# A two-layer graph network on eight cores: another plan for loading, converting and counting the adjacency blocks

**Profiler page.** The page is one execution under the profiler, slowest core; times in us unless marked ns, Lnnn a source line. Parts: engine busy times, 40 slices in busy tenths (PEclk is TensorE's granted clock), DMA queues, the critical chain, the costliest instruction groups (busy, mean ns, idle before and its releaser), DMA issues.

```text
span 687.2 us, 9596 instructions; the slowest of 8 cores (679.4 to 687.2 us)
## 1 busy us (share of the span) xinstructions
PE 655.4 (95%) x3570; PEld 333.9 (49%) x3570; DVE 459.2 (67%) x795; ACT 359.0 (52%) x770; POOL 128.2 (19%) x152
## 2 busy tenths in 40 slices
PE   6897999699999999999999887999999999999998
PEld 2343444244444444444456734555555555555554
DVE  6996697487765335845525376997997697789141
ACT  4895895456595543340530427985664654655010
POOL 2452452244251510000000294000000000000000
PEclk9999999899999999999999997999999999999999
DMA  8995677899888701752550780230000000000001
GB/s 256 316 303 180 168 180 250 213 267 304 302 271 271 240 1 32 167 110 60 125 108 13 171 307 1 63 76 16 1 1 0 1 1 1 0 1 1 1 0 51
DMA packets 67454, 83.03 MB, mean 121 GB/s; under 512 B 28368, under 2 KB 35536, under 8 KB 67408
## 3 DMA queue, kind: packets, MB, share of 16 engines
q1 hardware_dynamic: 67408, 82.43, 42.3%
HBM read 75.27 MB, written 0.85 MB: 111 GB/s over the span
## 4 chain that ended last, share of the span: by engine, by line
PE 74%; DVE 11%; DMA 6%; ACT 4%; issue 4%; POOL 1%; SPq 0%; DVEq 0%; ACTq 0%; POOLq 0%
PE z_ps L1418 31%; PE z_ps L1276 28%; PE o_ps L1328 8%; PE o_ps L1489 4%; DMA m_reg<-adjT_in 3%; DVE bst L671 2%; DMA x_reg<-x_in 1%; PE z_ps L1489 1%; DMA s_reg<-adjT_in 1%; DVE h_reg L676 1%; ACT junk L1073 1%; DVE x_reg L694 1%; DVE own_reg L695 1%; DVE x_reg L695 1%; ACT s_reg L1058 1%
## 5 line engine op out<-in xcount | busy, mean ns | idle before, releaser
L1418 PE MATMUL z_ps<-s_reg,x_reg 128*128 128x416 f16 x1248 | 221.6, 339 | 2.3 <-ACT s_reg L1223 1.3
L1418 PEld LDWEIGHTS z_ps<-s_reg,x_reg 128*128 128x128 f16 x1248 | 121.4, 98 | 101.0 <-issue 3.7
L1276 PE MATMUL z_ps<-x_reg,h_reg 128*128 128x512 fp8e4 x592 | 133.5, 384 | 6.1 <-DVE m_reg L767 6.1
L1276 PE MATMUL z_ps<-m_reg,h_reg 128*128 128x512 fp8e4 (+1 forms) x576 | 108.2, 344 | 4.2 <-DVE m_reg L767 2.4
L1276 PEld LDWEIGHTS z_ps<-x_reg,h_reg 128*128 128x128 f16 x592 | 58.3, 99 | 77.4 <-DVE x_reg L695 6.5
L1276 PEld LDWEIGHTS z_ps<-m_reg,h_reg 128*128 128x128 f16 x576 | 54.7, 98 | 48.6 <-issue 7.8
L1214 ACT ACTIVATE s_reg<-h_reg 128x832 f16<-128x832 f32 x51 | 46.0, 902 | 60.0 <-PE z_ps L1418 56.5
L1328 PE MATMUL o_ps<-m_reg 128*128 128x512 f16 x312 | 70.9, 379 | 0.0
L967 DVE SCALAR_TENSOR_TENSOR h_reg<-h_reg,m_reg 128x416 f32<-128x416 f32 x104 | 63.9, 655 | 9.8 <-ACT h_reg L1207 9.7
L1276 PE MATMUL z_ps<-own_reg,h_reg 128*128 128x512 fp8e4 x288 | 64.1, 379 | 5.9 <-POOL h_reg L626 5.9
L1207 ACT ACTIVATE h_reg<-o_ps,m_reg 128x416 f32<-128x416 f32 x104 | 66.7, 697 | 0.7 <-PE o_ps L1403 0.6
(11 more groups left out here) (160 smaller groups left out, 731.4 us busy)
## 6 DMA issues: line engine op xcount, KB each, us to landing
m_reg<-adjT_in SPq DMA_DIRECT2D x48, 512.0 KB, 9.5
s_reg<-adjT_in SPq DMA_DIRECT2D x30, 512.0 KB, 8.4
s_reg<-x_in SPq DMA_DIRECT2D x26, 256.0 KB, 3.2
x_reg<-x_in SPq DMA_DIRECT2D x12, 512.0 KB, 13.4
h_reg<-adjT_in SPq DMA_DIRECT2D x13, 416.0 KB, 10.2
s_reg<-W_in SPq DMA_DIRECT2D x20, 256.0 KB, 10.6
m_reg<-W_in SPq DMA_DIRECT2D x16, 256.0 KB, 2.9
x_reg<-a_in SPq DMA_DIRECT2D x4, 512.0 KB, 6.8
```

The lines of the kernel that those rows point to most:

```text
L1276: mm = nc.tensor.matmul(z_ps[:, k, 0:width(n)], h0[:, 2 * p + u, s, k * P:(k + 1) * P], a_buf(g)[:, u, 0:width(n)], start=p == 0 and u == ...
L1418: mm = nc.tensor.matmul(z_ps[:, k, 0:OWN], h1[:, 2 * p + u, hs, k * P:(k + 1) * P], hl_ring[:, q % HL_RING, ps, u], start=p == 0 and u == ...
```

**Timings so far.**

| of the profiled execution | value |
|---|---|
| its own time | 689.18 us |
| span of the slowest core | 687.2 us |
| TensorE busy | 655.4 us (95%) |
| VectorE busy | 459.2 us (67%) |
| ScalarE busy | 359.0 us (52%) |
| GpSimd busy | 128.2 us (19%) |
| chain that ended last | PE 74%, DVE 11%, DMA 6%, ACT 4%, issue 4%, POOL 1% |
| granted TensorE clock, 60 to 70 us | 0.83 |
| granted TensorE clock, 120 to 130 and 130 to 140 us | 0.89 and 0.77 |
| DMA share, 60 to 70, 80 to 90, 130 to 140 us | 0.22, 0.46, 0.97 |

**Reference program.**

```python
# --- layer 0 ---
h = jnp.maximum(_layernorm(x, axis=-1), 0.0)
A = (adj != 0)
x = x + A @ (h @ W0 + b0) / jnp.sum(A, axis=0)[:, None]
# --- layer 1 ---
h = jnp.maximum(_layernorm(x, axis=-1), 0.0)
ht = (h @ W1).reshape(N, 4, 512)            # 4 heads
src, dst = ht . a_src, ht . a_dst           # per head
att = softmax(leaky_relu(src + dst, 0.01) + adj)
x = x + mean over heads of att @ ht
```

**Modification.** Pairs are converted at other steps: three rather than one at step 12, and so on by RATES. ScalarE's degree counts begin at two a step for three steps, then four. W1's chunks are read at steps 28 to 38 and 50 to 54 rather than 19 to 40. W0's scale is computed behind block 0's low halves, its maximum stays where it was. Further conversions of a step in block 0 come behind the layer norm's scalars. GpSimd takes W1's maximum at its place 89 rather than 71, and VectorE uses it at step 57 rather than 52.

```diff
@@ -71,8 +71,9 @@
 SUM1_STEP = [56, 60, 64, 69, 74, 81]
 TILES1 = [t for t0, t1 in GROUPS1 for t in range(t0, t1)]
 DEG_STEP = 54
-RATES = [[1] * PAIRS, [1, 1, 2, 2, 3, 3, 2, 2, 1, 1, 1, 1, 1], [1, 2, 2, 2, 3, 3, 2, 2, 1, 1, 1, 1, 1],
-         [2, 3, 3, 3, 3, 3, 3, 2, 2, 2, 1, 1, 1], [3] * PAIRS]
+RATES = [[1] * 11 + [2, 3], [2, 2, 2, 2, 2, 2, 2, 2, 1, 1, 1, 1, 1], [2, 2, 2, 2, 2, 2, 2, 2, 1, 1, 1, 1, 1],
+         [3, 3, 3, 3, 3, 3, 2, 2, 2, 2, 2, 2, 2], [3] * PAIRS]
+COUNT_FROM = [0, 2, 4, 6]
 COUNTS = 4
 COUNT_LAG = 4
 W0_MAX_STEP = 11
@@ -80,9 +81,10 @@
 W1_CHUNKS = KT * H
 LATE_STEP = PAIRS - 3
 
-W1_STEPS = [*range(19, 24), *range(27, 37), 40]
+W1_STEPS = [*range(28, 39), *range(50, 55)]
 A_STEPS = [W1_STEPS[0] - 3, W1_STEPS[0] - 1, W1_STEPS[KT - 1] + 2, W1_STEPS[2 * KT - 1] + 1]
 W1_END = W1_STEPS[-1] + 1
+WMAX_AT = STEPS - 2
 TURN_LAG = 2
 TURN_RING = 4
 BY_DMA = NT - 2
@@ -98,6 +100,12 @@
 
 def tiles_in(n):
     return width(n) // P
+
+
+def counted_before(s):
+
+    late = s - PAIRS - len(COUNT_FROM) + 1
+    return COUNT_FROM[max(0, s - PAIRS)] if late < 0 else COUNT_FROM[-1] + COUNTS * late
 
 
 def w1_at(c):
@@ -121,7 +129,7 @@
         rate = RATES[min(s // PAIRS, len(RATES) - 1)][s % PAIRS] if s >= 0 else 1
         for _ in range(rate):
             g = len(place)
-            fits = [f for f in free if (f[0] == STEPS if g >= STEPS - PAIRS else g < f[0] < STEPS) and s >= f[1] and (f[2] is None or f[2] < min(s, COUNTS * (s - PAIRS)))]
+            fits = [f for f in free if (f[0] == STEPS if g >= STEPS - PAIRS else g < f[0] < STEPS) and s >= f[1] and (f[2] is None or f[2] < min(s, counted_before(s)))]
             if g == STEPS or not fits:
                 break
             slot = min(fits, key=lambda f: (f[0], -1 if f[2] is None else f[2]))
@@ -646,7 +654,7 @@
                     if g == 2 * PAIRS + 3:
                         pool.wait_ge(max_fold, 1)
                         nc.gpsimd.partition_all_reduce(max_bc[:], own_max[:, 0], P, RMAX).then_inc(max_all, 1)
-                    if g == W1_END + 30:
+                    if g == WMAX_AT:
                         pool.wait_ge(s_wmx, 2)
                         nc.gpsimd.partition_all_reduce(wmax[:], wmx1[:], P, RMAX).then_inc(s_wmax, 1)
                     column_sums(g)
@@ -874,7 +882,7 @@
                     for c in range(2, NG0):
                         if closes(c, s):
                             ln_variances(dve, *GROUPS0[c], GROUPS0[c][1])
-                    for g in convs(s):
+                    for g in convs(s)[:1]:
                         convert(g)
                     if s < PAIRS - 1:
                         low0(2 * s + 2)
@@ -883,9 +891,8 @@
                             ln_scalars(dve, *GROUPS0[c], c)
                     if s == W0_MAX_STEP:
                         w0_maximum()
-                    if s == W0_STEP:
-                        w0_scale()
-
+                    for g in convs(s)[1:]:
+                        convert(g)
 
                 for s in range(PAIRS, STEPS):
                     n, p = divmod(s, PAIRS)
@@ -911,6 +918,7 @@
                             for c in chunk:
                                 w1_chunk(c)
                     if s == PAIRS:
+                        w0_scale()
                         for k in range(KT):
                             w0_low(k)
                     if not convs(s):
@@ -923,7 +931,7 @@
                                                 apply_absolute_value=True).then_inc(s_wmx, 1)
                     if s == DEG_STEP:
                         degrees()
-                    if s == DEG_STEP - 2:
+                    if s == W1_END + 2:
                         w1_scale()
                     for c, at in enumerate(SUM1_STEP):
                         if 0 <= s - at - 1 < IT:
@@ -1164,7 +1172,8 @@
                         if s == count_step[b] + 1:
                             neighbours_out(b)
 
-                    count_to = min(plan[s - 2 if p >= LATE_STEP else s - 1], counted_to + COUNTS)
+                    count_to = min(plan[s - 2 if p >= LATE_STEP else s - 1],
+                                   counted_to + counted_before(s + 1) - counted_before(s))
                     for g in range(counted_to, count_to):
                         degrees(g)
                     counted_to = max(counted_to, count_to)
```

**Estimate beforehand.** The prediction took TensorE, 95% busy, to bound the kernel where the change acts, with only its pauses and slow clock to be won. 17 us lost less 10.5 won gave 690.5 + 6.5 = 697 us, range 687 to 703.

**Outcome.** Run time went up by 2.0%.

The changed kernel takes 704.68 us (median; the one before 690.09 us in the same comparison): ratio 1.0198, 95% interval 1.0174 to 1.0222. It is slower by 14.6 us, about 2%. The profiled execution took 704.47 us with a span of 702.5 us. Executions in which one die ran slowed down are left out of every ratio and range here, though not of the medians.

What follows compares the result with a forecast made beforehand.

Steps and rivals of the forecast that it cites:

- 10.5 us won: TensorE's pauses behind blocks 0 and 1 with their slow products: 1 to 2.8 us and 8.8 us, counted as won in all.
- its first mechanism: Chain from step 54's projection through GpSimd's maximum for W1 to TensorE's wait at step 55: 17 us lost.
- 14.4 us of pause: TensorE at step 55: a chain of 17.9 us in all, less 3.5 us of step 55's own products.
- the 7.6 us of GpSimd up to the end of its maximum: Term of the step 55 chain, after VectorE's 1.3 us; GpSimd was seen standing 7.24 us before such a maximum.
- the way to the other side: GpSimd's time before the maximum passes while waiting, whole first pause won: 10 us lost, 13 won, 687.5 us; faster 0.16.
- The 7.1 us from the maximum back to the sums: Term of the step 55 chain: GpSimd stands 7.10 us after such a maximum, before its last two column sums.
- the 8.8 us behind that block: Behind block 1: earlier pairs, fewer degree counts and no W1 there remove TensorE's 6.05 us pause and slow products.
- the first win: Behind block 0: W0's scale goes behind the low halves, shortening TensorE's 2.36 us pause and slow products; 1 to 2.8 us won.

**Why the prediction was right and wrong.**

The main cause of the 14.6 us is the move of W1's reads to later steps, through two waits in in-order lists: TensorE's wait for the last column sums at step 55, and its wait for VectorE behind block 2, which had stood for adjacency data held back in the load queue. With W1's chunks, maximum and scale back at their old steps, and all else as changed, the kernel took 687.4 us instead of 704.7. The two waits were taken away one by one: 10.9 us went with GpSimd's maximum for W1 behind its last column sum, 8.0 us with the load of the last head's vectors of a1 seven steps later, and with both the kernel took 686.8 us. (By the ratios to the kernel before, measured along with each, the two are 9.1 and 5.9 us.) What is left of the change makes it 0.3% faster than before (ratio 0.9967, 0.9950 to 0.9985), 2.3 to 2.6 us where I had counted 10.5 us won.

- **The direction and its first mechanism held.** I forecast a loss through the chain from the projection of step 54 over VectorE's last reduction, GpSimd's maximum, its last two column sums and ScalarE to TensorE's wait at step 55. The trace shows each link, and the wait was 6.8 to 7.6 us on the eight cores.
- **Its size was off.** I had put 14.4 us of pause and 2.7 us at the low clock, 17 in all; it was 7.2 us of pause in the mean of the cores and 9.1 to 10.9 us of time. The term that was too large is the 7.6 us of GpSimd up to the end of its maximum: it took 0.5 us. GpSimd had 23.9 us of waiting in which to get ready, and started 0.13 us after its input. I had named this as the way to the other side and should have made it the likely case. The 7.1 us from the maximum back to the sums were 7.50 here. The Trainium skill, in "GPSIMD Engine Reference", section "Instruction dispatch", says that the first call to freshly loaded code on GpSimd costs about 6 us and that no instruction of the profile shows it. The trace agrees as far as it can: the idle time put down to "issue" ahead of the maximum for W0, near the end of block 0, was 5.7 to 9.6 us on the eight cores before. That it is code loading no row shows by itself.
- **The step that failed: that without W1 in block 1 the 8.8 us behind that block would be won and not paid elsewhere.** Behind block 2 a new pause of 1.4 to 7.2 us came, with up to 3 us of slow clock. The load queue issues in order, and the load of the last head's vectors waited 8.4 to 9.8 us for VectorE to finish with the buffer; adjacency loads stood behind it. With that load seven steps later the pause was gone on six cores and 0.7 and 0.9 us on the others. So the loss that I did not count is 5.9 to 8.0 us. I had put the pause behind block 1 down to traffic shared with W1. The load queue of the kernel before, on its slowest core, shows a hold there too:

```profile
109.43 0.37 SPq L481 DMA_DIRECT2D s_reg<-adjT_in  x1
119.37 0.34 SPq L543 DMA_DIRECT2D x_reg<-a_in  x1
119.76 0.43 SPq L481 DMA_DIRECT2D s_reg<-adjT_in  x1
```

  It issued nothing from 109.8 to 119.4 us, since a load of a1's vectors stood 9.6 us for VectorE. The adjacency load behind it landed after 7.95 us, where 8.4 us is the median of its kind, and was what VectorE had waited 4.69 us for. But the hold was on all eight cores (7.5 to 9.6 us, longest on this one), and the long pause on this one alone; with W1 back at its old steps the hold stayed and no pause was over 2.1 us. So moving W1 moved the hold from a place where no cost of it shows on seven cores to one where every core paused.
- **The win was read from one core.** The 6.05 us pause behind block 1, which with its slow clock made the 8.8 us (8.7 when added up from its rows), stood on the slowest core only. From the timeline of another core of the kernel before, TensorE alone:

```profile
68.16 5.29 PE L1276 MATMUL z_ps<-m_reg,h_reg 128*128 128x512 fp8e4 x16 [6.21 <-DVE m_reg L767]
...
127.22 3.61 PE L1276 MATMUL z_ps<-x_reg,h_reg 128*128 128x512 fp8e4 x16 [1.54 <-DVE m_reg L767]
```

  Seven of eight cores had 1.53 to 1.55 us there. The next slowest core of that execution spanned 684.7 us against 687.2, so taking the whole pause away could bring 2.5 us there and not 8.8. The pause behind block 0 was the one that all cores had, 2.4 to 6.2 us.
- **Part of the first win was given back.** The pause behind block 0 did shrink, from 3.8 to 1.35 us in the mean, and no slow clock follows it; I had counted 1 to 2.8 us won. But TensorE now comes to its product with block 0's column sums, at step 15, before they are there and waits 0.6 to 4.4 us, in the mean 2.0. GpSimd was back from its maximum for W0 at 72.5 to 77.1 us (before at 70.7 to 74.2). With three conversions moved from block 0's end into block 1 the pause behind block 0 went wholly, TensorE waited 2.1 to 6.6 us at step 15 instead, and the kernel took 702.1 us, by its ratio (1.0197) no less than the changed one (1.0198). This floor I had not looked at. That ScalarE waited for GpSimd is in the timeline; why GpSimd came back some 2 us later in the mean than before stays open, since taking away the loads that I suspected changed the mean by only 0.6 us while the cores differ by 5 to 7.

**What to carry to other kernels.**

An in-order list holds more than its own next entry. Where an entry waits for another engine, count what stands behind it: here two column sums behind one maximum cost 9.1 to 10.9 us and a few adjacency loads behind one load that had to wait 5.9 to 8.0 us, and both were cured by changing the order, with no work removed. (The Trainium skill, in "PSUM — Partial Sum Buffer", section "Engine vs sequencer instructions", calls the queues of ScalarE, VectorE and GpSimd strictly first in, first out; the 23.9 us that GpSimd stood with column sums ready to do is that rule at work.) When a wait moves with the work that caused it, look for where it lands: the same kind of hold cost nothing that shows in block 1 on seven of eight cores, and every core paused for it behind block 2. And size a win on every core before adding it to the time of the slowest.

**What the runs showed of the hardware.**

GpSimd's switch between a maximum over partitions and plain sums costs in both directions, but the way in can be hidden by waiting. Where the input lay ready, 7.24 us of idle time stood ahead of W1's maximum (7.2 to 11.1 us over the eight cores); where GpSimd had waited 19 to 24 us for the input, the maximum started 0.13 or 0.14 us after it. The way back was 7.10 us on the slowest core in the first case (7.1 to 9.7 us over the cores) and 7.50 us in the second (6.8 to 7.6).

TensorE's pauses between 55 and 300 us, over all cores of the seven profiled executions: behind none under 1.9 us did the next products run slow. Behind every one of 3.65 us and more they did, in part or wholly at the lower of the clock's two levels (1.2 GHz): 12 products in 4.1 to 5.3 us rather than 2.75, 32 in 8.4 to 10.0 rather than 7.07. In between both were seen: in the kernel before, 16 products took 5.30 us behind a pause of 2.36 us on one core and 3.61 us behind one of 3.12 us on another. So the price of a pause is its length, from about 2 us on perhaps more, and from 3.65 us on 1.3 to 2.9 us more.
